# Expert rows weighted on ScalarE and added in DRAM by the scatter DMA, in place of a stored row per choice and a weighted sum at the end

### What is the reference?

```python
# x: (2, 1024, 512); 32 experts, 4 chosen per token, hidden width 256, one shared expert
h = _layernorm(x) * (1 + ca) + sa
x = x + ga * linear_attention(h)
h = _layernorm(x) * (1 + cb) + sb            # 2048 token rows of 512
scores = sqrt(softplus(h @ router_w.T))
_, idx = top_k(scores + expert_bias, 4)
topv = take(scores, idx); topv = topv / (topv.sum(-1) + 1e-20)
probs = zeros((2048, 32)); probs[token, idx] = topv
for e in range(32):
    out += probs[:, e] * (silu(clip(h @ wg[e].T)) * clip(h @ wu[e].T)) @ wd[e].T
out += clamped_swiglu(h, shared_gate_w, shared_up_w, shared_down_w)
x = x + gb * out
```

### What was edited?

Expert rows are scaled by the token's weight for that expert as they leave PSUM, and the scatter DMA adds them into `acc_dram`, one row per token, which SyncE begins with the shared expert's rows. The weights ride as 32 more columns of the gathered rows. Each scatter waits until the one before has landed. Empty slots add into 128 rows behind the last token. The end loads the sums, multiplies by gb and adds x, all on VectorE.

```diff
-        h2_dram = nc.dram_tensor("h2_rows", [TOK, D], F32).ap()
-        y_dram = nc.dram_tensor("expert_rows", [TOK * K, D], F32).ap()
+        h2_dram = nc.dram_tensor("h2_rows", [TOK, WX], F32).ap()
+        acc_dram = nc.dram_tensor("expert_sums", [TOK + P, D], F32).ap()
...
+            acc_v = acc_dram[0:TOK, :].rearrange("(t p) d -> p t d", p=P)
+            for t in range(NT):
+                if t == GT:
+                    sp.wait_ge(probs_ready, 1)
+                    sp.dma_start(h2_dram[:, D:WX].rearrange("(t p) e -> p t e", p=P), rt[:, 5]).then_inc(probs_stored, 16)
+                sp.wait_ge(sy_read, t + 1)
+                sp.dma_start(acc_v[:, t, :], srow[:, t % 2, :]).then_inc(sums_begun[t % 2], 16)
...
-            for j in range(4):
-                load_y(j, j)
...
+            for n in range(NT // 2):
+                sp.dma_start(sums[:, 2 * n:2 * n + 2, :], acc_v[:, 2 * n:2 * n + 2, :]).then_inc(y_loaded[n], 16)
+            for t in range(NT):
+                sp.wait_ge(out_ready, t + 1)
+                sp.dma_start(out_v[:, t, :], xs[:, t, :]).then_inc(out_stored, 16)
...
                 if not first:
                     pool.wait_ge(xt_done, u - 1)
+                    pool.wait_ge(p_taken, u - 1)
...
-            def send(u, i, par, nth, first=False):
+            def send(u, par, nth, first=False):
 
                 pool.wait_ge(y_ready, u + 1)
                 if not first:
-                    pool.wait_ge(stored[par], i * 16)
+                    pool.wait_ge(stored, u * 16)
                 pool.tensor_copy(stage[:, par, 1:2], tab[:, bass.ds(u, 1), 1]).then_inc(staged, 1)
                 wait_alone(staged, nth + 1)
-                pool.indirect_dma_start(out=y_dram, out_offset=bass.IndirectOffsetOnAxis(ap=stage[:, par, 1:2], axis=0),
-                                        in_=ye[:, par, :], in_offset=None, bounds_check=NONE - 1, oob_is_err=False)\
-                    .then_inc(stored[par], 16)
+                pool.indirect_dma_start(out=acc_dram, out_offset=bass.IndirectOffsetOnAxis(ap=stage[:, par, 1:2], axis=0),
+                                        in_=ye[:, par, :], in_offset=None, compute_op=ALU.add)\
+                    .then_inc(stored, 16)
...
-                    sc.wait_ge(stored[par], i * 16)
-                sc.activation(ye[:, par, :], ps[:, 6 + par, :], ACT.Copy).then_inc(y_ready, 1)
+                    sc.wait_ge(stored, t * 16 - 16)
+                sc.activation(ye[:, par, :], ps[:, 6 + par, :], ACT.Identity, scale=pcol[:, bass.ds(at, 1)]).then_inc(y_ready, 1)
...
+            def probs():
+
+                ve.wait_ge(sel_ready, NG)
+                link(ve.tensor_tensor(rt[:, 5], sel_bf, rt[:, 0], ALU.mult))
+                link(ve.tensor_reduce(psl[:, :], rt[:, 5], AX.X, ALU.add))
...
+                ve.tensor_tensor(rt[:, 5], rt[:, 5], psl[:, :].rearrange("p (t e) -> p t e", e=1).to_broadcast([P, NT, NE]),
+                                 ALU.mult).then_inc(probs_ready, 1)
...
+            def take_p(t, par):
+                e = ve.value_load(etab[0:1, 0, bass.ds(t, 1)], min_val=0, max_val=NE - 1)
+                ve.wait_ge(xt_done, t + 1)
+                ve.tensor_copy(pcol[:, bass.ds(t & 3, 1)], xg[:, par, bass.ds(e + D, 1)]).then_inc(p_taken, 1)
...
                     act_low(t - 1, 1 - par)
+                take_p(t + 1, 1 - par)
                 x_low(t + 1, 1 - par)
...
+            for t in range(NT):
+                if t % 2 == 0:
+                    ve.wait_ge(y_loaded[t // 2], 16)
+                link(ve.tensor_tensor(sums[:, t, :], sums[:, t, :], modrow[:, t // (T // P), ROWS.index(GB), :], ALU.mult))
+                ve.tensor_tensor(xs[:, t, :], xs[:, t, :], sums[:, t, :], ALU.add).then_inc(out_ready, 1)
```

More of the change, by code:

```diff
@@ L45 @@
 EG = C * I
-NONE = TOK * K
+WX = D + NE
 BATCH = 8
@@ L101, in layer @@
         iota_f = sb("iota_f", [P, P])
-        pk = sb("pk", [P, K, NT])
         psl = sb("psl", [P, NT])
@@ L107, in layer @@
         slot_f = sb("slot_f", [P, 2, K, NT])
-        from_none_i = sb("from_none_i", [P, K, NT], I32)
+        from_none_i = sb("from_none_i", [P, NT], I32)
+        pcol = sb("pcol", [P, 4])
         stage = sb("stage", [P, 2, 2], I32)
@@ L129, in layer @@
         qh = w_qh[:, 4 * C * D:].rearrange("p (c t) -> p c t", c=C)
+        sums = w_qh[:, 4 * C * D:].rearrange("p (t n) -> p t n", t=NT)
         hT_hi = [over("hT_hi0", "work", 0, [P, C, GC]), over("hT_hi1", "w_big", CB * PART, [P, C, GC])]
@@ L140, in layer @@
         tab = top[:, 0:2 * TABW].bitcast(I32).rearrange("p (t two) -> p t two", two=2)
-        from_none = work[:, D // 2:D // 2 + K * NT].rearrange("p (k t) -> p k t", k=K)
+        from_none = work[:, D // 2:D // 2 + NT]
         actS = work[:, C * GC:2 * C * GC].rearrange("p (b i t) -> p b i t", b=2, i=IC)
@@ L174, in layer @@
         onehot = work[:, 2 * D:4 * D].bitcast(BF16).rearrange("p (k t e) -> p k t e", k=K, e=NE)
[L176 to L187, removed]
+        ye = scratch[:, 0:2 * D].rearrange("p (b n) -> p b n", b=2)
+        xg = work[:, 0:2 * WX].rearrange("p (b n) -> p b n", b=2)
+        xgT_hi = over("xgT_hi", "work", 2 * WX, [P, 2, D])
+        guc = work[:, 2 * WX + 2 * D:2 * WX + 2 * D + 4 * I].rearrange("p (b n) -> p b n", b=2)
+        xgT_lo = over("xgT_lo", "work", 2 * C * GC, [P, 2, D])
+        actT_hi = over("actT_hi", "work", 2 * C * GC + 2 * D, [P, 2, I])
+        actT_lo = over("actT_lo", "work", 2 * C * GC + 2 * D + 2 * I, [P, 2, I])
         at_place = w_flat[:, 3 * C * D:3 * C * D + 2 * BATCH * P].rearrange("p (b n j) -> p b n j", b=2, j=P)
@@ L213, in layer @@
         h2_ready, h2_stored = sem("h2_ready"), sem("h2_stored")
+        probs_ready, probs_stored, p_taken = sem("probs_ready"), sem("probs_stored"), sem("p_taken")
         logits_done, abs_l, exp_l, ln_l = sem("logits_done"), sem("abs_l"), sem("exp_l"), sem("ln_l")
@@ L220, in layer @@
         clip_ready, silu_ready, actS_ready = sem("clip_ready"), sem("silu_ready"), sem("actS_ready")
-        sy_done, sy_read, sy_added = sem("sy_done"), sem("sy_read"), sem("sy_added")
+        sy_done, sy_read = sem("sy_done"), sem("sy_read")
+        sums_begun = [sem(f"sums_begun{n}") for n in range(2)]
         staged, passed = sem("staged"), sem("passed")
         gathered = [sem(f"gathered{n}") for n in range(2)]
-        stored = [sem(f"stored{n}") for n in range(2)]
+        stored = sem("stored")
         landed = [sem(f"landed{n}") for n in range(RING)]
@@ L231, in layer @@
         all_stored = sem("all_stored")
-        y_loaded = [sem(f"y_loaded{n}") for n in range(4)]
-        sum_ready, out_ready, out_stored = sem("sum_ready"), sem("out_ready"), sem("out_stored")
+        y_loaded = [sem(f"y_loaded{n}") for n in range(NT // 2)]
+        out_ready, out_stored = sem("out_ready"), sem("out_stored")
         number = {}
@@ L326, in _ @@
                 load_expert(e, e)
-            h2_v = h2_dram.rearrange("(t p) d -> p t d", p=P)
+            h2_v = h2_dram[:, 0:D].rearrange("(t p) d -> p t d", p=P)
             for g in range(NG):
@@ L345, in ring_step @@
                 sp.sem_inc(arrived, 1)
+            sp.dma_start(acc_dram[TOK:TOK + P, :], xs[:, 0, :]).then_inc(sums_begun[0], 16)
             for s in range(RING):
                 ring_step(0, s, False)
+            acc_v = acc_dram[0:TOK, :].rearrange("(t p) d -> p t d", p=P)
[5 more added lines that the diff above has]
+                sp.dma_start(acc_v[:, t, :], srow[:, t % 2, :]).then_inc(sums_begun[t % 2], 16)
             sp.wait_ge(tables_ready, 1)
@@ L352, in _ @@
                     ring_step(i, s, True)
-            y_v = y_dram.rearrange("(t p k) d -> p t (k d)", p=P, k=K)
             sp.wait_ge(all_stored, 1)
-            def load_y(i, j):
-                sp.dma_start(qh[:, j, :], y_v[:, bass.ds(i, 1), :].rearrange("p t n -> p (t n)")).then_inc(y_loaded[j], 16)
-            for j in range(4):
-                load_y(j, j)
[L364 to L374, removed]
+            for n in range(NT // 2):
[3 more added lines that the diff above has]
+                sp.dma_start(out_v[:, t, :], xs[:, t, :]).then_inc(out_stored, 16)
             sp.wait_ge(out_stored, 16 * NT)
@@ L405, in _ @@
                                pattern=[[1, P]], channel_multiplier=-1).then_inc(consts, 1)
-            pool.iota(from_none_i[:, :, :], pattern=[[-1, K], [-P * K, NT]], base=NONE, channel_multiplier=-K).then_inc(consts, 1)
+            pool.iota(from_none_i[:, :], pattern=[[-P, NT]], base=TOK, channel_multiplier=-1).then_inc(consts, 1)
             pool.iota(part_i[:, :], pattern=[[0, 1]], base=0, channel_multiplier=1).then_inc(consts, 1)
@@ L438, in _ @@
                 h2_row(t)
[L440 to L445, removed]
             def wait_alone(signal, value):
@@ L466, in _ @@
                         select(n)
-                if kind == "out" and g < NG - 1:
-                    add_shared(g)
                 if kind == "first":
```

(87 more changed lines are left out.)

### What does the profiler show before the change?

How to read it: one execution, slowest core, us unless ns; L and a number is a source line. 1 busy time by engine, 2 the same in 40 slices (tenths; PEclk the granted TensorE clock), 3 DMA queues, 4 the chain that set the end, 5 groups by cost and what they waited for, 6 DMA issues and landing times.

```text
span 969.0 us, 15373 instructions
## 1 busy us (share of the span) xinstructions
PE 790.5 (82%) x3612; PEld 587.4 (61%) x3614; DVE 625.0 (65%) x1058; ACT 359.2 (37%) x559; POOL 403.1 (42%) x449
## 2 busy tenths in 40 slices
PE   6699999989895789788899978999999899992000
PEld 1377788878662334364777766877887777881000
DVE  3855454247776636878676667676867577653996
ACT  1433223122243341102455656555656455541000
POOL 1000000003756135410466665666666566662565
PEclk9899999999998799898999998999999999997555
DMA  9600000040114100000256565655746566424883
GB/s 341 270 0 1 1 1 1 1 195 1 44 45 165 52 0 1 0 14 20 77 206 219 206 242 199 210 209 202 261 171 235 196 238 216 171 84 191 283 282 126
DMA packets 40172, 130.23 MB, mean 134 GB/s; under 512 B 6281, under 2 KB 6409, under 8 KB 37584
## 3 DMA queue, kind: packets, MB, share of 16 engines
q1 hardware_dynamic: 27264, 91.85, 25.8%
q0 software_dynamic: 12880, 38.03, 11.9%
HBM read 104.68 MB, written 29.36 MB: 138 GB/s over the span
## 4 chain that ended last, share of the span: by engine, by line
PE 47%; DVE 17%; issue 12%; DMA 10%; POOL 9%; ACT 3%; POOLq 1%; DVEq 1%; ACTq 0%; SPq 0%
PE ps L748 10%; PE ps L750 10%; PE ps L749 10%; PE ps L761 8%; DMA work<-h_rows,stage 7%; DVE w_qh L1495 5%; PE ps L892 2%; DVE work L1353 2%; PE ps L927 2%; POOL stage L483 2%; POOL expert_rows L485 2%; POOL stage L457 2%; POOL work L459 1%; PE ps L773 1%; PE ps L743 1%
## 5 line engine op out<-in xcount | busy, mean ns | idle before, releaser
L748 PE MATMUL ps<-hi_ring,xgT_hi 128*128 x320 | 134.1, 419 | 9.8 <-DVE w_big L1405 7.0
L459 POOL DMA_INDIRECT work<-h_rows,stage x81 | 103.9, 1283 | 64.5 <-POOL stage L457 47.9
L750 PE MATMUL ps<-hi_ring,xgT_lo 128*128 x320 | 127.1, 397 | 0.0
L749 PE MATMUL ps<-w_big,xgT_hi 128*128 x320 | 126.5, 395 | 0.0
L1405 DVE TENSOR_TENSOR w_big<-w_big,hi_ring (+1 forms) x64 | 112.4, 1762 | 5.1 <-issue 5.1
L485 POOL DMA_INDIRECT expert_rows<-work,stage x80 | 82.6, 1032 | 75.7 <-POOL stage L483 66.6
L413 POOL TENSOR_TENSOR xs<-xs,scratch 128x512 f32<-128x512 f32 x12 | 15.7, 1315 | 234.8 <-DVEq L1265 234.8
L667 ACT ACTIVATE hi_ring<-w_big (+1 forms) x64 | 94.7, 1484 | 15.2 <-issue 9.4
L748 PEld LDWEIGHTS ps<-hi_ring,xgT_hi 128*128 128x128 f32 x320 | 61.2, 191 | 20.8 <-issue 10.9
L1398 DVE TENSOR_TENSOR xgT_lo<-ps,xgT_hi 128x512 fp32r<-128x512 f32 x81 | 56.0, 691 | 24.8 <-ACT xgT_hi L663 20.0
L750 PEld LDWEIGHTS ps<-hi_ring,xgT_lo 128*128 128x128 f32 x320 | 61.1, 191 | 13.5
(11 more groups left out here) (224 smaller groups left out, 1713.4 us busy)
## 6 DMA issues: line engine op xcount, KB each, us to landing
w_big<-in_gate_dram SPq DMA_DIRECT2D x32, 512.0 KB, 3.5
w_big<-in_up_dram SPq DMA_DIRECT2D x32, 512.0 KB, 4.6
w_big<-in_down_dram SPq DMA_DIRECT2D x32, 512.0 KB, 6.0
w_qh<-expert_rows SPq DMA_DIRECT2D x16, 1024.0 KB, 5.0
w_big<-in_wmod_dram SPq DMA_DIRECT2D x6, 1024.0 KB, 12.8
xs<-in_x_dram SPq DMA_DIRECT2D x4, 1024.0 KB, 15.1
h_rows<-work SPq DMA_DIRECT2D x4, 1024.0 KB, 4.3
out_dram<-xs SPq DMA_DIRECT2D x16, 256.0 KB, 2.2
```

Source lines behind the costliest of these rows:

```text
L459: pool.indirect_dma_start(out=xg[:, par, :], out_offset=None, in_=h2_dram, in_offset=bass.IndirectOffsetOnAxis(ap=stage[:, par, 0:1], axis ...
L748: pe.matmul(out, hi, w_hi, start=first, stop=False)
L749: pe.matmul(out, hi, w_lo, start=False, stop=False)
L750: return pe.matmul(out, lo, w_hi, start=False, stop=last)
```

### How fast was the old version?

| what | us |
|---|---|
| median of 3 runs (lowest, highest) | 970.8 (967.77, 973.15) |
| the profiled execution's span | 969.0 |
| first and last scatter of expert rows issued, 80 in all | 473.4, 881.6 |
| GpSimd's copy ahead of a scatter, median; its wait behind it, in all | 0.205; 66.6 in 73 waits |
| TensorE, longest wait of L748 for VectorE's L1405 | 7.0 |
| TensorE busy, 500 to 580 and 660 to 740 | 72.0 and 78.3 of 80 |
| TensorE, VectorE, ScalarE, GpSimd busy in the span | 790.5, 625.0, 359.2, 403.1 |

### What was expected?

Two stages decide: the close after the last expert row, and the expert loop with its serial scatters. 970.8 - 49 (close) - 5 (weights) + 20 (loop) = 937 us; predicted 935 us, range 908 to 995.

### What happened to the run time?

Change in run time: +9.6%.

The changed kernel takes 1064.4 us (median; 1061.8 to 1067.6) against 971.2 us (four runs each), a ratio of 1.096 (95% interval 1.093 to 1.099): 93 us slower. Its profiled execution spans 1063.3 us.

A forecast was written before the change was run, and what follows sets the result against it.

The forecast's parts named there:

- The closing stage, 85 us to 36: After the last expert row lands: 27 us of products and adds, 4.8 load, 4.5 to the end; 49 us saved.
- The weights leaving VectorE, 5 us: Where TensorE waited 7.0 us for VectorE: moving the weights off VectorE saves perhaps 5 us.
- The serial wait makes the landing count: Expert loop: each scatter must wait until the one before has landed, since both add to the same rows.
- A landing of 4.3 us: Expert loop: time from an adding scatter's issue to its landing, against 3.0 us for the plain scatter and 4.7 for the gather.
- the cycle: Expert loop: time from one scatter's issue to the next, claimed 4.1 to 5.8 us and more under load, taken as 5.4.
- 1.1 us between a landing and the next issue: Expert loop, after each scatter's landing: about 0.2 us of copy and 0.9 us of waiting before the next issue.
- 20 us lost in the loop: Expert loop: 80 tiles at 0.25 us each lost, from a cycle of 5.4 us against scatters 5.17 us apart.
- The way named as the strongest to the other side: Expert loop: landing after 5.5 us, 6.6 us per tile, 115 us added, about 1030 us; slower by over 0.5% had 0.24.
- Wider rows, the column copy, the later fetch: nothing: Expert loop: wider gather rows, a column copy on VectorE and the fetch waiting for it were counted as costing nothing.

### Why was the prediction wrong?

It forecast 935 us with 70% for faster; the kernel took 1064.4 us against 971.2. The main cause of the loss: an adding scatter lands 5.9 us after its issue where a plain one took 3.0 (medians from 500 to 860 us; the mean of all 80 is 5.7), and since all add to one array, each must wait for the one before. That chain paces the loop at 7.14 us per tile where it ran at 5.17, which costs 156 us; the shorter close and the earlier start give back 62. With a plain scatter under the same serial wait the kernel took 918.1 us, and with the adding scatter spread over two arrays, so that each waits only for the one two tiles before, 945.0 us; either one is faster than before, though the first leaves out the addition of rows and the second the other array in the close. With both the addition and the wait taken out it took 912.9 us. So the addition alone costs 32 us, the wait alone 5, within the noise, and both together 152: the loss is their product.

- **The closing stage, 85 us to 36.** Right in kind; the gain was 58 us and not 49, since the stage takes 27.6 us. The pair of product and add was priced at twice the 0.83 us between the starts of a product and its add, 1.66 us per tile, in a place where the product read PSUM. In the new close the add starts 0.72 us after the product and the next product 0.61 us after the add, 1.33 us together. The load takes 3.8 us in place of 4.8, and the last add is followed by 2.4 us to the end (1060.18 + 0.69 to 1063.3), not 4.5.
- **The weights leaving VectorE, 5 us.** About right: the first scatter is issued 6.7 us earlier. The first gather, which stands ahead of the place where the weights were made, is issued 1.6 us earlier already (430.2 against 431.8), so some 5 us are left for the weights and the other work that moved there; no run parts these.
- **The serial wait makes the landing count.** Right as a mechanism, and the chain was the right one to work out: landing, copy, wait, issue. GpSimd waited for the landing at 79 of 80 scatters, and landings are 79% of the chain that ended last from 500 to 860 us. The Trainium skill, in "DMA: Bandwidth & Descriptors", section "Rules for kernel authors", says that an accumulating DMA reads its destination and writes it later, that another write which lands in between is lost, and that one should wait for the earlier DMA's semaphore. No run here tried it without the wait; with two arrays the scatter just before writes elsewhere, so the wait for it can go.
- **A landing of 4.3 us.** This is the step that failed, the mis-sized term. It was put between the plain scatter's 3.0 and the gather's 4.7, though an adding scatter has to read rows, as the gather does, and to write them, as the plain scatter does. It measured 5.7 us on average (median 5.9 from 500 to 860 us), and 4.92 where nothing else moved, where a plain one took 2.72. Of the 2.2 us between these, 0.6 may be GpSimd's issue (1.60 us in place of 0.99). With half of each row, the landing with nothing else moving was 3.87 us and the kernel took 979.4 us, so about 1 us per 256 columns goes by the bytes; how much of that a plain scatter would lose as well wasn't measured. What the loop adds to the quiet landing is the experts' weight loads: without nearly all of them in the loop, the landing fell to 4.9 us (mean 5.0), the distance between scatters from 7.14 to 6.57 us and the time to 1016.4 us. Of the 1.7 us by which the cycle was forecast too short (5.4 against 7.14), the landing is 1.4.
- **1.1 us between a landing and the next issue.** Too low: 1.43 on average in the changed kernel, 0.17 until the copy of 128 indices starts, 0.41 for the copy and 0.86 of idle time behind it, and 1.57 in the kernel with hardly any weight loads. The copy, taken at its median of 0.2 us, sometimes takes 1.7. With the mean landing of 5.70 us the sum closes: 5.70 + 1.43 = 7.13, against the 7.14 us from one scatter to the next.
- **20 us lost in the loop.** With 0.25 us per tile over TensorE's pace it could only hold for a landing close to 4.3. Past the point where the chain is the slower one, each microsecond of landing costs 80 us over the 80 tiles. The loop lost 156 us. The way named as the strongest to the other side, a landing of 5.5 us and a time of about 1030 us, is what happened, and further; it was given 24%.
- **Wider rows, the column copy, the later fetch: nothing.** Nearly right: with a plain scatter and two arrays scatters started 5.28 us apart, 0.11 more than in the kernel before, 9 us in all, in which the scatters of the empty slots' rows, skipped before, are counted too. How those 9 us divide wasn't tried.

The Trainium skill, in "DMA: Bandwidth & Descriptors", section "Issuing engines are not separate DMA queues", says that all issuing engines' transfers run on the same 16 DMA engines. The runs agree: with the adding scatter the three weight loads of an expert land after 4.7, 5.8 and 7.5 us (medians of the whole kernel) where they took 3.5, 4.6 and 6.0, and with the plain scatter in its place they took 3.6, 4.8 and 6.2. The other way round, taking the weight loads away brought the scatter's median landing down from 5.9 to 4.9 us.

### What carries over to other kernels?

When a change makes transfers wait for each other, their landing turns from a hidden latency into a pace: compare it, with what passes between it and the next issue, with the time of a loop step before anything else. Take the mean under load and not the middle of a range. Here a step of 5.17 us bore a landing of up to about 3.7 us (an estimate, 5.17 - 1.43), and a mean landing of 5.7 us lost the loop. The gather's 4.7 us alone would have warned: 4.7 + 1.1 = 5.8 us per step loses 50 us, as much as the close was to gain, though not yet the 156 that were lost. An accumulation in DRAM wants two or more independent arrays if its landing is near the step; with two arrays the same additions cost 32 us instead of 152. The 945.0 us of that kernel leave out the second array in the close. An estimate of what it adds there is 11 to 14 us, from 16 more adds at 0.66 us each, or 4.2 MB more at the 311 GB/s that the changed kernel moved in its close; that would be 956 to 959 us against 971. Nobody ran it.

### What did the runs show of the hardware?

- An indirect scatter of 128 rows of 2 KB that adds occupies GpSimd for 1.60 us at the median, with rows of 1 KB as well, and a plain one of 2 KB rows for 0.99.
- With nothing else moving an adding scatter of 2 KB rows landed after 4.92 us, one of 1 KB rows after 3.87, a plain one of 2 KB rows after 2.72.
- From 500 to 860 us the adding scatters of the changed kernel land after a median of 5.9 us; spread over two arrays and issued 5.61 us apart, after 5.1 us, and the gathers beside them after 5.3 us in place of 4.7. These scatters overlapped little, so what two that run side by side in full would cost isn't shown.
- VectorE's `scalar_tensor_tensor` over 512 columns took either 0.75 us or 1.52 to 1.61 us in the close of the kernel before. In its trace the 18 short ones ran beside no product or add of GpSimd, and each of the 30 long ones ran beside one. In the close of the changed kernel, with GpSimd idle, `tensor_tensor` of the same width took 0.69 us. No run took GpSimd's work away and left the rest.
- From 500 to 860 us the granted clock of TensorE was 0.98 before and 0.90 after, each a mean of stretches at its upper level (2.4 GHz) and at its lower (1.2 GHz), where TensorE was busy 336.1 and 275.8 of the 360 us; with the plain scatter under the serial wait it was 0.98 again. Over the whole kernel a matmul of the first product took 446 ns on average in place of 419. From 500 to 860 us 79% of the chain that ended last are landings of scatters and next to nothing is TensorE's, so this came with the loss and didn't make it.
